# An attention step that issues the next step's scores ahead of the next round's projection

## The chip, the cores and the metric

The kernel runs on one core of a Trainium2 chip. The metric is the device time of one execution in microseconds, as a median of several runs. Below, PE is TensorE, DVE is VectorE, ACT is ScalarE, POOL is GpSimd and SP is the engine that issues most DMAs.

## The reference

One transformer layer on x of 4 x 1024 x 512 in float32: attention, then a routed and a shared feed-forward. What matters here is the attention, with 16 heads of 128 and causal masking:

```
xn     = layernorm(x)
q      = rope(rmsnorm(xn @ wq))                      # per head
latent = xn @ w_kv_down
k      = rmsnorm(concat(rope(latent @ w_k_rope), latent @ w_k_nope))
v      = latent @ wv
p      = softmax(causal(q @ k.T / sqrt(128)))
x      = x + concat_heads(p @ v) @ wo
x      = x + feed_forward(layernorm(x))              # router, 32 experts, top 4, shared expert
```

Products are made in three passes (high by high, high by rest, rest by high) of a split of each float32 operand, which line 40's helper `mm3` issues; lines 43, 44 and 45 are its three matmuls.

## The kernel before

A short stage prepares the weights (wv and wo are multiplied ahead), attention follows, and then the feed-forward's stages. Attention works one batch of 1024 rows after the other and, in it, in 8 rounds of two heads each: 32 rounds in all. A round has 16 steps: step u treats the 128 query rows of tile 7 - u // 2 for head u % 2 of the pair. Its scores are as wide as the causal mask leaves: 1024 columns for u = 0 and 1, then 896, 896, 768, 768 and so on, down to 128 for u = 14 and 15.

The order of the work is written out by hand as lists. `attention_bodies` (line 186) builds, for each kind of round, a list of steps, and a step is a list of items such as `("scores", u + 1, 0)`. TensorE issues the items of a step in the order of the list. The other engines go over the same list, but ACT and DVE pick items out by kind in an order of their own (`of("softmax")`, `of("probs")` and so on), POOL treats only "stats", "normal" and "project", and SP only "project" and the outputs. There are five kinds of rounds: the first, the start of a later batch, the regular one (a loop of 6 in each batch), the end of a batch and the last one; a short tail follows them. A prologue ahead of them has lists of its own.

The items that matter:

- "scores" (line 830, TensorE): q of one tile times k, into one of two score slots in PSUM, then a mask matmul (line 842) that signals the slot as filled. The scores of step n wait until the exponential of step n - 2, which read the same slot, is done (`exp_done`, line 835).
- "softmax": DVE takes the negated row maximum from the slot (line 670), ACT the exponential with the sum of the row (line 573).
- "probs" (line 799): TensorE transposes the probabilities of two steps ago into one of two `turn` banks (line 805); ACT and DVE split them into high and rest (lines 540 and 629), after which the bank is free.
- "project" (line 818): for one tile, q and k of the two heads of the next round: 15 matmuls into one bank of `misc` (two banks, taken in turn by everything that uses `misc`). ACT then forms four sums of squares (line 620), DVE drains the bank (line 674), which frees it, and POOL scales and rotates the rows (lines 511 to 532). ACT does the squares as the last work of a step; DVE does the drain in the next step, behind that step's maximum.
- "turn_qk" (line 773): transposes what a projection gave, several steps later.
- "values" (line 761): the latents times the transposed probabilities, into `misc`.
- "out" and "late_out" (line 808): two products into two uses of `misc`, which DVE adds to the accumulator (line 692).

In a regular round the steps 1, 3, 5, 7, 9, 10, 11 and 12 have one projection each (`project_at`), the steps 4, 8, 13 and 15 have outputs, the steps 2, 6, 10 and 14 have values. In the round that ends a batch the projections stand in the steps 7 to 13 (`late_project_at`), as the next batch's rows must be normalised first. A bank of `misc` is waited for before each use in this way:

```python
def free_bank(*use):
    at = body.misc[use]
    if not static or misc0 + at >= 2:
        pe.wait_ge(misc_free, misc0 + (at - 1))
    return misc[:, (misc_odd + at) % 2, :]
```

Step 4 of a regular round, for example, reads on TensorE: turn_qk 0, the two products of out 1, the transposed probabilities of step 2, the two of late_out 0, the scores of step 5. The second product of out 1 takes the bank that projection 1, in step 3, has used.

Of the kernel before, what the change touches and what calls it, by code (L numbers as in the profile page):

```python
# [185 lines left out]
def attention_bodies():  # L186
    values_at = {GROUP * n + GROUP + 2: n for n in range(GROUPS)}
    outs_at = {8: [7], 13: [5], 15: [3], 16 + 4: [1]}
    late_outs_at = {8: [6], 13: [4], 15: [2], 16 + 4: [0]}
    project_at = {1: [0], 3: [1], 5: [2], 7: [3], 9: [4], 10: [5], 11: [6], 12: [7]}  # L190
    turn_qk_at = {4: [0], 6: [1], 8: [2], 10: [3], 12: [4], 13: [5], 14: [6], 15: [7]}
    stats_at = {0: [0, 1], 1: [2], 2: [3], 3: [4], 4: [5], 5: [6], 6: [7]}
    turn_x_at = {2: [0], 3: [2], 4: [3], 5: [4], 6: [5], 7: [6], 8: [7]}
    last_turn_x_at = {2: [1]}
    lat_at, turn_lat_at = {5: [1], 9: [0]}, {6: [1], 10: [0]}
    late_project_at = {7: [0], 8: [1], 9: [2], 10: [3], 11: [4], 12: [5, 6], 13: [7]}
    late_turn_qk_at = {10: [0], 11: [1], 12: [2], 13: [3], 14: [4, 5], 15: [6, 7]}

    def values(u, after):
        if u < STEPS and u in values_at:  # L200
            return [("values", values_at[u], 0)]
        if after and u + STEPS in values_at:
            return [("values", values_at[u + STEPS], 1)]
        return []

    def outs(u, after, at):
        return [("out", t, 0) for t in at.get(u, [])] + [("out", t, 1) for t in at.get(u + STEPS, []) if after]

    def body(after, heads, fresh, split):
        steps = []  # L210
        for u in range(STEPS):
            step = []
            if fresh:
                step += [("stats", k, 0) for k in stats_at.get(u, [])]
                step += [("normal", k, 0) for k in stats_at.get(u - 1, [])]
                step += [("turn_x", k, 0) for k in turn_x_at.get(u, [])]
            if heads:
                step += [("turn_qk", i, 0) for i in (late_turn_qk_at if fresh else turn_qk_at).get(u, [])]
            step += values(u, after) + outs(u, after, outs_at)
            if u >= 2:  # L220
                step.append(("probs", u - 2, 0))
            elif after:
                step.append(("probs", u - 2 + STEPS, 1))
            if fresh:
                step += [("turn_lat", n, 0) for n in turn_lat_at.get(u, [])]
                step += [("last_turn_x", k, 0) for k in last_turn_x_at.get(u, [])]
                step += [("lat", n, 0) for n in lat_at.get(u, [])]
            step += [("late_" + what, t, back) for what, t, back in outs(u, after, late_outs_at)]
            if heads:
                step += [("project", i, 0) for i in (late_project_at if fresh else project_at).get(u, [])]  # L230
            if split and u == 3:
                step.append(("split_lat", 0, 0))
            step.append(("softmax", u, 0))
            if u + 1 < STEPS:
                step.append(("scores", u + 1, 0))
            elif heads:
                step.append(("scores", 0, -1))
            steps.append(step)
        return Body(steps)

    first_steps = [[("stats", 0, 0), ("stats", 1, 0), ("normal", 0, 0)]]
    for k in range(TB):
        step = [("stats", k + 2, 0)] if k + 2 < TB else []
        step += [("normal", k + 1, 0)] if k + 1 < TB else []
        first_steps.append(step + [("turn_x", k, 0)])
    first_steps.append([("lat", 1, 0), ("project", 0, 0)])
    first_steps.append([("turn_lat", 1, 0), ("lat", 0, 0), ("project", 1, 0)])
    first_steps.append([("turn_lat", 0, 0), ("project", 2, 0)])
    for i in range(TB):
        first_steps.append([("turn_qk", i, 0)] + ([("project", i + 3, 0)] if i + 3 < TB else []))  # L250
    first_steps.append([("scores", 0, -1)])
    tail_steps = []
    for u in range(5):
        step = values(u, True) + outs(u, True, outs_at)
        step += [("probs", u - 2 + STEPS, 1)] if u < 2 else []
        tail_steps.append(step + [("late_" + what, t, back) for what, t, back in outs(u, True, late_outs_at)])
    return (Body(first_steps), body(False, True, False, True), body(True, True, False, True),
            body(True, True, False, False), body(True, True, True, False), body(True, False, False, False),
            Body(tail_steps))

# [1540 lines left out]
```

## Time and profile before

| | |
|---|---|
| time, median of 3 runs (lowest, highest) | 3903.04 us (3902.70, 3904.28) |
| the profiled execution | 3907.04 us, its span 3905.3 us |
| mean granted TensorE clock of that execution | 0.954 |
| TensorE (PE) busy | 3414.8 us, 87% of the span |
| DVE busy | 2212.6 us, 57% |
| ACT busy | 1714.9 us, 44% |
| POOL busy | 1950.4 us, 50% |
| first and last scores | 202.9 and 2533.1 us from the span's start |

A row of a timeline gives the start of an instruction, its duration, engine, line, operation, what it writes and reads, and a count where several were merged; a bracket tells the idle time of the engine just before it and what ended it. Matmuls overlap: the start of the next tells how long one holds the engine, and the modelled end of one is later than that. A row of the list of waits gives the waiting engine, tile and line, the releaser, the time in total, the number of times and the longest. A row of the windows gives, for a stretch, each engine's busy time with its count of instructions, then the granted TensorE clock (1.00 is 2.4 GHz, 0.50 is 1.2 GHz), the DMA's share and GB/s.

### The profile page before, as it was taken

The numbers are of one execution on the slowest core, as the hardware profiler recorded it, in microseconds if no ns is written. First come the engines' busy times: TensorE is split into PE (matmuls) and PEld (weight loads), VectorE is DVE, ScalarE is ACT, GpSimd is POOL, SyncE is SP. The second block draws the span as 40 slices with busy tenths as digits, with TensorE's granted clock in tenths as the row PEclk, the third lists the DMA queues.
The fourth block names the chain that finished last, engine by engine and source line by source line (L and its number), as shares of the span: only waits on it lengthen the run. The fifth ranks groups of instructions, "written<-read, shape, count | busy, mean of one in ns | idle before, by whom it ended". The sixth has DMA issues, their size and how long they took to land. (4 is left out here: it accounts for less than half of the span.)

```text
span 3905.3 us, 67370 instructions
## 1 busy us (share of the span) xinstructions
PE 3414.8 (87%) x19108; PEld 2780.3 (71%) x19109; DVE 2212.6 (57%) x3914; ACT 1714.9 (44%) x5019; POOL 1950.4 (50%) x3171
## 2 busy tenths in 40 slices
PE   2389999799999799999799999959994999999997
PEld 1378888678888688888678888737773777667775
DVE  3266666566676567667567667655553443334343
ACT  3255555355555355555355555423331333333332
POOL 1544445344544454444354454224334777777773
PEclk8699999899999899999899999979997999999999
DMA  7200101021100120011111010022213666666664
GB/s 301 84 16 36 38 35 46 30 76 36 38 33 26 51 76 29 31 38 35 46 68 39 35 38 35 35 103 86 65 54 99 148 158 160 160 159 155 158 130 65
DMA packets 97047, 297.85 MB, mean 76 GB/s; under 512 B 14561, under 2 KB 15074, under 8 KB 91554
## 3 DMA queue, kind: packets, MB, share of 16 engines
q1 hardware_dynamic: 52290, 193.28, 14.1%
q0 software_dynamic: 44640, 103.18, 12.3%
q8 instruction: 52, 0.85, 0.1%
q14 instruction: 65, 0.53, 0.0%
HBM read 208.99 MB, written 87.43 MB: 76 GB/s over the span
## 5 line engine op out<-in xcount | busy, mean ns | idle before, releaser
L540 ACT ACTIVATE at_pT_hi<-at_turn 128x384 fp32r<-128x384 f32 (+3 forms) x768 | 356.2, 491 | 692.9 <-PE at_turn L805 692.5
L629 DVE TENSOR_TENSOR at_pT_lo<-at_turn,at_pT_hi 128x384 fp32r<-128x384 f32 (+3 forms) x768 | 402.5, 551 | 362.4 <-ACT at_pT_hi L540 361.7
L511 POOL TENSOR_TENSOR at_sums_eps<-at_sums,at_att_eps 128x4 f32<-128x4 f32 x256 | 51.6, 201 | 996.6 <-ACT at_squares L620 996.6
L670 DVE TENSOR_REDUCE at_minus_max<-at_slot 128x1 f32<-128x512 f32 (+7 forms) x512 | 383.9, 750 | 262.6 <-PE at_slot L842 262.6
L573 ACT ACTIVATE at_probs<-at_slot,at_minus_max 128x512 f32<-128x512 f32 (+7 forms) x512 | 382.4, 747 | 111.2 <-DVE at_minus_max L670 107.2
L692 DVE SCALAR_TENSOR_TENSOR at_acc<-at_misc,at_row_inv,at_acc 128x512 f32<-128x512 f32 x512 | 382.7, 748 | 41.6 <-PE at_misc L45 12.7
L805 PE MATMUL at_turn<-at_ident,at_probs 128*128 128x128 f32 x2304 | 359.1, 282 | 16.5 <-DVE at_pT_lo L629 7.3
L620 ACT ACTIVATE at_squares<-at_misc 128x128 f32<-128x128 f32 x1024 | 268.3, 278 | 133.0 <-PE at_misc L45 132.5
L43 PE MATMUL at_misc<-at_wqk_hi,at_xT_hi 128*128 128x256 f32 x1024 | 312.2, 305 | 4.1 <-DVE at_latT_lo L629 2.1
L43 PE MATMUL at_misc<-at_wvo_hi,at_oT_hi 128*128 128x512 f32 x512 | 247.8, 484 | 70.4 <-DVE at_qk L674 39.2
L805 PEld LDWEIGHTS at_turn<-at_ident,at_probs 128*128 128x128 f32 x2304 | 271.4, 144 | 51.1 <-DVE at_pT_lo L629 14.4
L525 POOL TENSOR_TENSOR at_turned<-at_qk,at_rope 128x64 f32<-128x64 f32 x1024 | 297.4, 322 | 20.0
L45 PE MATMUL at_misc<-at_wqk_hi,at_xT_lo 128*128 128x256 f32 x1024 | 291.4, 285 | 0.0
L44 PE MATMUL at_misc<-at_wqk_lo,at_xT_hi 128*128 128x256 f32 x1024 | 291.1, 284 | 0.0
L518 POOL TENSOR_TENSOR at_qk<-at_qk,at_rstd 128x512 f32<-128x512 f32 x256 | 266.4, 1040 | 37.9 <-DVE at_qk L674 1.8
L1548 POOL DMA_INDIRECT out<-ex_y,ex_token x160 | 255.3, 1596 | 53.2 <-issue 44.0
L43 PE MATMUL at_slot<-at_qkT_hi 128*128 128x512 f32 (+3 forms) x768 | 272.8, 355 | 6.1 <-ACT at_probs L573 4.6
L43 PE MATMUL ex_gate_up<-ex_w_hi,ex_rowsT_hi 128*128 x640 | 268.5, 420 | 8.2 <-DVE ex_rowsT_lo L1627 2.5
L514 POOL TENSOR_TENSOR at_rstd<-at_sums_eps,at_minus_half 128x4 f32<-128x4 f32 x256 | 260.6, 1018 | 20.0
L44 PE MATMUL at_slot<-at_qkT_lo,at_qkT_hi 128*128 128x512 f32 (+3 forms) x768 | 267.9, 349 | 0.0
L45 PE MATMUL at_slot<-at_qkT_hi,at_qkT_lo 128*128 128x512 f32 (+3 forms) x768 | 266.2, 347 | 0.0
L43 PE MATMUL at_misc<-at_pT_hi,at_lat_hi 128*128 128x512 f32 (+1 forms) x640 | 250.4, 391 | 2.7 <-DVE at_pT_lo L629 2.7
(269 smaller groups left out, 9168.4 us busy)
## 6 DMA issues: line engine op xcount, KB each, us to landing
ex_w_raw<-in_w SPq DMA_DIRECT2D x32, 1536.0 KB, 7.4
at_wqk_hi<-scratch_w_hi SPq DMA_DIRECT2D x33, 640.0 KB, 3.8
at_wqk_lo<-scratch_w_lo SPq DMA_DIRECT2D x33, 640.0 KB, 5.0
at_wvo_hi<-scratch_w_hi SPq DMA_DIRECT2D x32, 512.0 KB, 3.6
at_wvo_lo<-scratch_w_lo SPq DMA_DIRECT2D x32, 512.0 KB, 4.4
pw_raw<-in_attn_w SPq DMA_DIRECT2D x8, 1280.0 KB, 8.4
at_x_in<-in_x SPq DMA_DIRECT2D x32, 256.0 KB, 2.6
at_acc<-in_x SPq DMA_DIRECT2D x16, 512.0 KB, 4.8
```

The costliest lines, as they stand in the source:

```text
L43: pe.matmul(out, a, b, start=start, stop=False)
L44: pe.matmul(out, a, b_rest, start=False, stop=False)
L45: last = pe.matmul(out, a_rest, b, start=False, stop=stop)
L518: nc.gpsimd.tensor_tensor(tile, tile, rstd[:, n, :].unsqueeze(2).to_broadcast([P, 4, DK]), ALU.mult).then_inc(qk_scaled, 1)
L525: nc.gpsimd.tensor_tensor(turned[:, o, 2 * kind:2 * kind + 2], both[:, 2 * kind:2 * kind + 2], rope[:, o, t, kind].unsqueeze(1).to_broadca ...
L540: nc.scalar.activation(dst, src, ACT.Copy).then_inc(signal, 1)
L573: nc.scalar.activation(probs[:, buffer, at:at + width], slot[:, u % 2, 0:width], ACT.Exp, bias=minus_max[:, u % 2:u % 2 + 1], accum_out=ro ...
L620: last = nc.scalar.activation(squares[:, k, :], bank("project", i)[:, k * DK:(k + 1) * DK], ACT.Square, accum_out=sums[:, i, k:k + 1])
L629: nc.vector.tensor_tensor(dst, src, high, ALU.subtract).then_inc(signal, 1)
L670: nc.vector.tensor_reduce(minus_max[:, one], slot[:, u % 2, 0:width], AXIS_X, ALU.max, negate=True).then_inc(max_ready, 1)
L692: nc.vector.scalar_tensor_tensor(out=acc[:, t, :], in0=bank("out", t, h), scalar=row_inv[:, column:column + 1], in1=acc[:, t, :], op0=ALU. ...
L805: last = nc.tensor.transpose(into[:, k - blocks[0], :], probs[:, buffer, at + k * P:at + (k + 1) * P], ident[:])
```

## The change

The items of a projection are put into the step behind the scores of the next step, not ahead of them, in the four kinds of rounds that have heads to project: the first, the start of a batch, the regular one and the end of a batch. The prologue, the last round and the tail are as before.

```diff
@@ in body(after, heads, fresh, split), for each step u
             step += [("late_" + what, t, back) for what, t, back in outs(u, after, late_outs_at)]
-            if heads:
-                step += [("project", i, 0) for i in (late_project_at if fresh else project_at).get(u, [])]
             if split and u == 3:
                 step.append(("split_lat", 0, 0))
             step.append(("softmax", u, 0))
             if u + 1 < STEPS:
                 step.append(("scores", u + 1, 0))
             elif heads:
                 step.append(("scores", 0, -1))
+            if heads:
+                step += [("project", i, 0) for i in (late_project_at if fresh else project_at).get(u, [])]
             steps.append(step)
```

## Rows read from the trace of the kernel before

**Rows 1.** Windows: a stretch of 72 us in the regular rounds.
```profile
486.00:558.00 72.00, 69.63 (x442) 58.63 (x441) 49.14 (x83) 40.74 (x142) 34.31 (x75) 1.00 0.09 33
```
**Rows 2.** The list of waits, of TensorE, whole span.
```profile
PE at_misc L43 <- DVE at_qk L674: 39.2, 88, 1.8
...
PE at_turn L777 <- POOL at_qk L532: 22.8, 10, 3.7
...
PE at_turn L805 <- DVE at_pT_lo L629: 7.3, 29, 0.3
```
**Rows 3.** Timeline of TensorE: step 1 of a regular round, into step 2.
```profile
414.33 0.36 PE L43 MATMUL at_misc<-at_wqk_hi,at_xT_hi 128*128 128x256 f32 x1
...
416.09 0.28 PE L45 MATMUL at_misc<-at_wqk_hi,at_latT_lo 128*128 128x256 f32 x1
416.21 0.39 PE L43 MATMUL at_slot<-at_qkT_hi 128*128 128x512 f32 x1
...
417.43 0.23 PE L842 MATMUL at_slot<-at_mask_b,at_ident_b 128*128 128x128 bf16 x1
417.47 0.48 PE L43 MATMUL at_misc<-at_pT_hi,at_lat_hi 128*128 128x512 f32 x1
```
**Rows 4.** Timeline of ACT at the same place: the end of exp(0).
```profile
415.26 0.19 ACT L573 ACTIVATION_READ_ACCUMULATOR at_probs<-at_slot,at_minus_max 128x1 f32 x1
```
**Rows 5.** Timeline of TensorE: step 1 of the last round, which has no projections.
```profile
2487.06 0.50 PE L43 MATMUL at_slot<-at_qkT_hi 128*128 128x512 f32 x1 [0.85 <-ACT at_probs L573]
...
2488.39 0.23 PE L842 MATMUL at_slot<-at_mask_b,at_ident_b 128*128 128x128 bf16 x1
```
**Rows 6.** Timeline of TensorE: steps 3 and 4 of a regular round.
```profile
423.95 0.28 PE L45 MATMUL at_misc<-at_wqk_hi,at_latT_lo 128*128 128x256 f32 x1
...
425.12 0.23 PE L842 MATMUL at_slot<-at_mask_b,at_ident_b 128*128 128x128 bf16 x1
425.19 0.61 PE L777 MATMUL at_turn<-at_ident,at_qk 128*128 128x128 f32 x4
...
427.00 0.50 PE L43 MATMUL at_misc<-at_wvo_hi,at_oT_hi 128*128 128x512 f32 x1 [0.51 <-DVE at_qk L674]
```
**Rows 7.** Timeline of DVE at the same place.
```profile
425.39 0.96 DVE L670 TENSOR_REDUCE at_minus_max<-at_slot 128x1 f32<-128x768 f32 x1 [0.80 <-PE at_slot L842]
426.26 0.68 DVE L674 TENSOR_TENSOR at_qk<-at_misc,at_norm_rows 128x512 f32<-128x512 f32 x1
```
**Rows 8.** Timeline of TensorE: steps 7 and 8 of a regular round.
```profile
444.56 0.28 PE L45 MATMUL at_misc<-at_wqk_hi,at_latT_lo 128*128 128x256 f32 x1
...
445.38 0.23 PE L842 MATMUL at_slot<-at_mask_b,at_ident_b 128*128 128x128 bf16 x1
...
446.99 0.50 PE L43 MATMUL at_misc<-at_wvo_hi,at_oT_hi 128*128 128x512 f32 x1 [0.23 <-DVE at_qk L674]
```
**Rows 9.** Timeline of DVE at the same place.
```profile
446.25 0.68 DVE L674 TENSOR_TENSOR at_qk<-at_misc,at_norm_rows 128x512 f32<-128x512 f32 x1
```
**Rows 10.** Timeline of TensorE: steps 12 and 13 of a regular round.
```profile
397.05 0.28 PE L45 MATMUL at_misc<-at_wqk_hi,at_latT_lo 128*128 128x256 f32 x1
397.17 0.28 PE L43 MATMUL at_slot<-at_qkT_hi 128*128 128x256 f32 x1
...
397.53 0.23 PE L842 MATMUL at_slot<-at_mask_b,at_ident_b 128*128 128x128 bf16 x1
...
399.37 0.50 PE L43 MATMUL at_misc<-at_wvo_hi,at_oT_hi 128*128 128x512 f32 x1 [0.46 <-DVE at_qk L674]
```
**Rows 11.** Timeline of DVE at the same place.
```profile
398.62 0.69 DVE L674 TENSOR_TENSOR at_qk<-at_misc,at_norm_rows 128x512 f32<-128x512 f32 x1 [0.40 <-ACT at_squares L620]
```
**Rows 12.** Windows: the end of a batch, then the start of the next.
```profile
799.00:810.00 11.00, 10.79 (x52) 8.61 (x53) 6.78 (x10) 4.02 (x10) 0.15 (x1) 0.84 0.33 109
...
813.50:830.00 16.50, 14.42 (x100) 12.55 (x99) 13.99 (x21) 11.00 (x34) 6.46 (x18) 1.00 0.19 60
```
**Rows 13.** Timeline of TensorE in these two stretches: the waits that begin them or lie in them.
```profile
799.21 1.11 PE L777 MATMUL at_turn<-at_ident,at_qk 128*128 128x128 f32 x4 [2.84 <-POOL at_qk L532]
...
821.45 0.50 PE L43 MATMUL at_misc<-at_wvo_hi,at_oT_hi 128*128 128x512 f32 x1 [1.76 <-DVE at_qk L674]
```

## The prediction

> **What bounds the kernel now.** I read the windows first, then the list of TensorE's waits, then the timelines of TensorE, VectorE (DVE) and ScalarE (ACT) over one regular round. In the regular rounds TensorE is the bound: in a stretch of 72 us it is busy 69.6, at the full granted clock, while DVE has 49 and ACT 41 [rows 1]. So an order on TensorE matters only through the waits that it makes or removes. The list of waits [rows 2] holds few: 39.2 us in 88 waits before an output product, released by DVE line 674 (the drain of a projection out of its PSUM bank), 22.8 us on GpSimd's rotation at batch boundaries, 7.3 us on transposed probabilities. The reader should see that the scores, which move, hardly ever make TensorE wait today, and that the projection, which they move past, already does, one step later.
>
> Of the 32 rounds (8 in each of 4 batches) 24 are regular; one begins the kernel's first batch, three begin and three end the others, and one, without projections, is the last of all. Eight of a regular round's sixteen steps hold a projection: 1, 3, 5, 7, 9, 10, 11, 12. Three of them (3, 7, 12) stand ahead of an output step (4, 8, 13), whose second product reuses the bank of that projection; these are the 88 waits.
>
> **What the change does to the queues.** Only TensorE's list is reordered. ACT, DVE and GpSimd pick their work by kind, so their order stays, and the numbering of PSUM banks stays, as scores take no such bank. SP issues the same loads in the same order; its load of the next wqk follows projection 7 by half a microsecond more and is wanted a round later. Nothing is added or removed; the cost lies in waits and in pipeline fill.
>
> **Part 1: scores(2) meet a wait in step 1.** Scores(u+1) reuse the score slot of scores(u-1) and wait until ACT has exponentiated it. Steps 0 and 1 hold little but scores on TensorE, so exp(0) is late. Today projection 0 starts at 414.33, its last matmul at 416.09, and the scores follow at 416.21 without a wait [rows 3], because exp(0) ended at 415.26 + 0.19 = 415.45 meanwhile [rows 4]. The projection is that wait's cover, and the change takes it away: the scores would be asked for at 414.33 and start at about 415.50, which is 1.17 us lost. The last round has no projections and shows this order: scores(2) wait 0.85 us on exp(0) [rows 5]; its bracket is shorter, since it counts only from the modelled end of the transpose before. Behind the waiting scores stands projection 0, then all of TensorE.
>
> Two sizes of fill belong here. The 896-wide scores take 1.22 us (416.21 to 417.43) right behind a projection [rows 3], and 1.33 when they are first after a transpose [rows 5]: +0.10, taking nothing of it for the wait. The next matmul starts 0.04 after the mask matmul where a product follows [rows 3], 0.07 where a transpose does [rows 6]: -0.03. So step 2 starts at 415.50 + 1.33 + 0.04 + 1.88 (the projection, 414.33 to 416.21) = 418.75 instead of 417.47; its first product no longer pays the 0.09 or so of fill behind the mask: **+1.19 us** a round. Bounds: 0 (exp(0) in time after all) and 1.3.
>
> **Part 2: the drain before an output step.** After its last matmul a projection needs ACT's four sums of squares, then DVE's drain. At step 13 the last matmul starts at 397.05 [rows 10] and the drain at 398.62 [rows 11]: 1.57 us, and TensorE's second product starts 0.75 after that, at 399.37, having waited. Today the scores run in these 1.57 us; afterwards they stand ahead of the projection and cover nothing. The last matmul comes later by the scores' stretch plus 0.10 + 0.04.
> - Step 13: scores 397.17 to 397.53, 0.36 [rows 10]; +0.14 is 0.50, and the drain follows the squares today already: **+0.50**.
> - Step 8: the scores' stretch is 445.38 - 444.56 - 0.12 = 0.70 [rows 8]; the last matmul moves from 444.56 to 445.40, the drain to 446.97 instead of 446.25 [rows 9]: **+0.72**.
> - Step 4: the stretch is 425.12 - 423.95 - 0.12 = 1.05 [rows 6]; the last matmul moves to 425.14, the drain to 426.71. Today the drain starts at 426.26, because it stands behind the maximum of the 768-wide scores in DVE's queue (425.39, 0.96 us) [rows 7]; this gate vanishes, but that of the squares comes later than it: **+0.45**.
> TensorE had waited in all three, so nothing absorbs these. Bounds: 0, if some of the wait were idle room I don't see, and the whole stretches, 0.50 + 0.84 + 1.19 = 2.53 in place of 1.67.
>
> **Part 3: fill in the other projection steps.** Steps 5, 9, 10 and 11 end in no such wait: 0.10 - 0.03 = 0.07 each, **+0.28**. Bounds 0 and 0.4. Their scores find their slot free, as exp(u-1) is about a whole long step old.
>
> **The sum.** A regular round: 1.19 + 0.50 + 0.72 + 0.45 + 0.28 = 3.14; 24 of them 75.4. The three rounds that start a later batch have no gain or loss at step 4, where ACT and DVE are held by the split of the latents and TensorE waits 1.76 us for the drain already [rows 13]: 3 x 2.69 = 8.1. The very first round has neither the output step 4 nor the transposes ahead of step 1: 0.72 + 0.50 + 0.28 = 1.5. In the three rounds that end a batch GpSimd's rotations gate TensorE at the end (the 22.8 us [rows 2], part of them in the prologue); their chain starts later by a 384-wide stretch, between 0.36 and 0.70, plus 0.14, say 0.8 with some fill: 2.4, bounds 0 and 4. The last round has no projections and no change, nor has anything behind attention. Together 87 us on the profiled execution's 3907.04 us (its span is 3905.3; it lies 0.1% over the median of 3903.04): 3903 + 87 = **3990 us**, 2.2% slower.
>
> **Rivals.**
> - **The clock falls.** A round would have four waits of about 0.9 us by their brackets where it has three of 0.2 to 0.5 [rows 6, 8, 10]. If they lowered the granted clock once a round: the stretch behind a wait of 2.84 us [rows 13] shows a mean of 0.84 over 11 us [rows 12], that is 3.5 us at 1.2 instead of 2.4 GHz, 1.8 us lost; 27 rounds make 48, so about 4038. Against it: after the wait of 1.76 us the clock stays at 1.00 [rows 12, 13], and so it does in the regular stretch with its shorter ones [rows 1]. The Trainium skill (TensorE: Matmul & The Clock Gate, "A second HAM failure mode: psum-queue depth-cycling") says that short idle spells of TensorE between groups of matmuls, if they recur often enough, set its clock swinging between the two levels; by that rule the time would be the 4038, and the trace so far speaks against it. Chance 0.09.
> - **Only one of the two waits grows.** Without Part 1 it is 3990 - 27 x 1.19 = 3958; with Part 1 and half of Part 2, about 3968. For it: Part 1 hangs on an arrival 1.1 us ahead of exp(0); against it: the last round shows just that. Chance 0.09.
> - **The early maximum pays (faster).** DVE's maximum runs under the projection and leaves the drain's way; place: steps 4 and 8. It decides by the chain from last matmul to drain: a gain needs less than 2.31 - 1.19 = 1.12 us at step 4, 1.69 - 0.84 = 0.85 at step 8, 1.57 - 0.50 = 1.07 at step 13, and it is 1.57 because four squares on ACT follow the projection's last matmul. If they were out of the way, the 39.2 us of waits would go: 3864 without the wait of Part 1 (chance 0.04), and with its 32 us 3896, no change (0.04).
> - **The change does nothing.** Each engine runs its own list, so TensorE can't take the projection first while the scores wait; that is in the case of no change above.
>
> **How the numbers follow.** The forecast has 0.74, with 3965 to 4010 of its own. The range leaves out the rival on the clock and the unchanged or faster cases and takes in the lone-wait ones: 3948 to 4015. A measurement of this kernel can tell about 0.2% from no change: slower 0.92, same 0.04, faster 0.04.
>
> **What the next profile would show.** Step 1: a wait of the scores on ACT line 573, about 0.85 by bracket, in some 27 rounds (about 23 us in the list of waits). Line 674's 39.2 us grow to about 39.2 + 24 x 1.67 + 4 x 1.22, some 84. A regular round is 3.1 us longer, with the clock at 1.00. DVE's idle time ahead of its maxima hardly changes the end. The forecast is wrong if the scores of step 1 start at once behind the transpose, if the drain at steps 4, 8 or 13 starts no later after the start of its step than now, or if the granted clock dips inside regular rounds.

## The result, and the profile after

| | before | after |
|---|---|---|
| time, median (lowest, highest) | 3902.87 us (3902.52, 3904.28), 4 runs | 3992.96 us (3988.58, 3998.57), 4 runs |
| ratio, with 95% interval | | 1.0231 (1.0213 to 1.0249) |
| the profiled execution's span | 3905.3 us | 3987.7 us |
| TensorE busy | 3414.8 us, 87% | 3437.6 us, 86% |

The change makes the kernel 2.3% slower. The forecast was 3990 us. The instructions are the same in number. TensorE is busy for 23 us more, most of it in the regular rounds, one of which has 66.4 us of busy time before and 67.3 after: a matmul ahead of a wait counts as busy up to its modelled end, so a new wait adds to the busy time as well. The rest of the 82 us by which the span grew is idle time. From its first to its last mask matmul attention takes 2414.0 us, 86.1 more than before (2327.9); the stretch ahead of it is 4.2 us shorter in the trace after, and nothing in it was changed. The list of waits of TensorE, whole span, after (to be read beside [rows 2]):

```profile
PE at_misc L43 <- DVE at_qk L674: 71.5, 89, 1.7
...
PE at_slot L43 <- ACT at_probs L573: 29.6, 32, 1.2
PE at_misc L43 <- DVE at_oT_lo L629: 26.0, 30, 1.4
PE at_turn L777 <- POOL at_qk L532: 25.0, 10, 3.6
...
PE at_turn L805 <- DVE at_pT_lo L629: 8.9, 29, 0.5
```

Two lines grew by more than 4 us: the second product of an output, waiting for the drain of a projection, from 39.2 to 71.5 us, and the scores waiting for an exponential, which before were this line of the same list:

```profile
PE at_slot L43 <- ACT at_probs L573: 4.6, 5, 1.2
```

That is 25 us more in 27 more waits, one in each of the 24 regular rounds and of the three that start a batch. Together the two lines grew by 57 us. The timeline of TensorE after, in order of time: the output steps 4, 8 and 13 of one round (beside [rows 6, 8, 10]); step 1 of the next round and its way into step 2 (beside [rows 3] and [rows 5]); that round's step 4, and its steps 12 and 13:

```profile
432.19 0.50 PE L43 MATMUL at_misc<-at_wvo_hi,at_oT_hi 128*128 128x512 f32 x1 [0.90 <-DVE at_qk L674]
...
452.96 0.50 PE L43 MATMUL at_misc<-at_wvo_hi,at_oT_hi 128*128 128x512 f32 x1 [0.90 <-DVE at_qk L674]
...
474.74 0.50 PE L43 MATMUL at_misc<-at_wvo_hi,at_oT_hi 128*128 128x512 f32 x1 [0.55 <-DVE at_qk L674]
...
489.64 0.28 PE L805 MATMUL at_turn<-at_ident,at_probs 128*128 128x128 f32 x1
490.85 0.50 PE L43 MATMUL at_slot<-at_qkT_hi 128*128 128x512 f32 x1 [0.93 <-ACT at_probs L573]
...
492.18 0.23 PE L842 MATMUL at_slot<-at_mask_b,at_ident_b 128*128 128x128 bf16 x1
492.22 0.37 PE L43 MATMUL at_misc<-at_wqk_hi,at_xT_hi 128*128 128x256 f32 x1
...
493.98 0.28 PE L45 MATMUL at_misc<-at_wqk_hi,at_latT_lo 128*128 128x256 f32 x1
494.10 0.40 PE L43 MATMUL at_misc<-at_pT_hi,at_lat_hi 128*128 128x512 f32 x1
...
504.04 0.50 PE L43 MATMUL at_misc<-at_wvo_hi,at_oT_hi 128*128 128x512 f32 x1 [0.90 <-DVE at_qk L674]
...
544.29 0.28 PE L45 MATMUL at_misc<-at_wqk_hi,at_latT_lo 128*128 128x256 f32 x1
...
544.70 0.66 PE L777 MATMUL at_turn<-at_ident,at_qk 128*128 128x128 f32 x4
```

Scores(2) start at 490.85, 1.21 us behind the transpose that precedes them. ACT's timeline after has exp(0) ending just ahead of that, at 490.61 + 0.19 = 490.80:

```profile
490.61 0.19 ACT L573 ACTIVATION_READ_ACCUMULATOR at_probs<-at_slot,at_minus_max 128x1 f32 x1
```

The projection follows the mask matmul after 0.04 us, where it used to do its work under this wait. The rows with releaser L674 mark the output steps 4, 8, 13 and again 4. Beside [rows 6] and [rows 10], the same marks of before, steps 4 and 8 of one round:

```profile
358.21 0.50 PE L43 MATMUL at_misc<-at_wvo_hi,at_oT_hi 128*128 128x512 f32 x1 [0.51 <-DVE at_qk L674]
...
378.22 0.50 PE L43 MATMUL at_misc<-at_wvo_hi,at_oT_hi 128*128 128x512 f32 x1 [0.23 <-DVE at_qk L674]
```

| stretch of a regular round | before | after | longer | forecast |
|---|---|---|---|---|
| step 4 to step 8 | 358.21 to 378.22, 20.01 | 432.19 to 452.96, 20.77 | 0.76 | 0.79 |
| step 8 to step 13 | 378.22 to 399.37, 21.15 | 452.96 to 474.74, 21.78 | 0.63 | 0.71 |
| step 13 to the next step 4 | 399.37 to 427.00, 27.63 | 474.74 to 504.04, 29.30 | 1.67 | 1.64 |
| round | 68.79 | 71.85 | 3.06 | 3.14 |

24 rounds make 73 of the 86 us by which attention grew. DVE's timeline after shows why the drain comes late (beside [rows 7] and [rows 11]): the maximum of step 4, then its drain; the drain of step 13.

```profile
501.10 0.94 DVE L670 TENSOR_REDUCE at_minus_max<-at_slot 128x1 f32<-128x768 f32 x1
503.29 0.69 DVE L674 TENSOR_TENSOR at_qk<-at_misc,at_norm_rows 128x512 f32<-128x512 f32 x1 [1.25 <-ACT at_squares L620]
...
545.86 0.69 DVE L674 TENSOR_TENSOR at_qk<-at_misc,at_norm_rows 128x512 f32<-128x512 f32 x1 [0.95 <-ACT at_squares L620]
```

The maximum is early, as the change wants it, and DVE then stands idle for 1.25 us until ACT has the squares. The granted clock in the same stretch of regular rounds as in [rows 1] stays at 1.00, while TensorE's busy time falls from 69.63 to 67.47 us:

```profile
486.00:558.00 72.00, 67.47 (x421) 56.45 (x421) 47.16 (x82) 38.18 (x132) 32.17 (x72) 1.00 0.09 33
```

### The profile page after: what moved, and what is told of

The parts are those of the page before. It is cut to its first block and busy times, and to the rows that moved or that the text cites. A ratio compares the mean times of both kernels' runs of the same rounds, so it can differ in the third digit from the quotient of the medians.

```text
span 3987.7 us, 67370 instructions
## 1 busy us (share of the span) xinstructions
PE 3437.6 (86%) x19108; PEld 2793.1 (70%) x19109; DVE 2201.8 (55%) x3914; ACT 1710.7 (43%) x5019; POOL 1953.4 (49%) x3171
## 5 line engine op out<-in xcount | busy, mean ns | idle before, releaser
L674 DVE TENSOR_TENSOR at_qk<-at_misc,at_norm_rows 128x512 f32<-128x512 f32 x256 | 177.0, 691 | 379.2 <-ACT at_squares L620 379.2
L805 PE MATMUL at_turn<-at_ident,at_probs 128*128 128x128 f32 x2304 | 358.5, 281 | 18.4 <-DVE at_pT_lo L629 8.9
L43 PE MATMUL at_misc<-at_wvo_hi,at_oT_hi 128*128 128x512 f32 x512 | 249.2, 487 | 99.5 <-DVE at_qk L674 71.5
L43 PE MATMUL at_slot<-at_qkT_hi 128*128 128x512 f32 (+3 forms) x768 | 294.8, 384 | 31.0 <-ACT at_probs L573 29.6
L805 PEld LDWEIGHTS at_turn<-at_ident,at_probs 128*128 128x128 f32 x2304 | 272.2, 144 | 52.9 <-DVE at_pT_lo L629 18.4
```

What stands on the lines that cost most here:

```text
L43: pe.matmul(out, a, b, start=start, stop=False)
L805: last = nc.tensor.transpose(into[:, k - blocks[0], :], probs[:, buffer, at + k * P:at + (k + 1) * P], ident[:])
```

## Experiments: the change undone part by part

Ratios are against the kernel before on the same chip, whose median there was 3904.8 to 3907.2 us with single runs from 3901.8 to 3914.4; so ratios are compared, not medians. In each of the first four runs one line chooses the steps in which the projection keeps its old place ahead of the scores (`fresh` is true in the rounds that end a batch; `every` stands here for all steps):

```diff
+            ahead = () if fresh else (1,)               # first run: the steps with the old order
+            ahead = () if fresh else (3, 7, 12)         # second
+            ahead = every if fresh else (1, 3, 7, 12)   # third
+            ahead = () if fresh else every              # fourth
+            if heads and u in ahead: step += [("project", ...)]
             step.append(("softmax", u, 0))
             ... scores ...
-            if heads: step += [("project", ...)]
+            if heads and u not in ahead: step += [("project", ...)]
```

**Old order in step 1 alone.**

> The changed kernel, with the old order in step 1 alone (projection 0 ahead of scores(2) in the first, starting and regular rounds); all else stays changed. My theory: the wait of scores(2) on exp(0) goes from 27 rounds, and 27 x 1.21 = 33 us with it: about 3958 us from 3990 to 3993, and the list of waits shows at_slot <- at_probs line 573 back at some 5 us from 29.6. Rival 1 (the wait only moves: what is saved in step 1 is waited for again at the drain of step 4 or at the transposes of step 3): 3985 to 3993. Rival 2 (the drains carry all of the loss): no change, 3990.

Measured: 1.0142 (1.0127 to 1.0158), 0.89% or 35 us less than after; in the trace attention is 33.6 us shorter than after. The wait is gone, and none takes its place:

```profile
PE at_misc L43 <- DVE at_qk L677: 71.5, 89, 1.7
...
PE at_slot L43 <- ACT at_probs L576: 4.6, 5, 1.2
```

The drains' 71.5 us stand as in after. Both rivals fall.

**Old order in steps 3, 7 and 12 alone.**

> The changed kernel, with the old order in steps 3, 7 and 12 alone, the steps ahead of an output step. My theory: the drain is covered by the scores again; 24 x (0.45 + 0.72 + 0.50) + 4 x 1.22 = 45 us come back: about 3946 us; line 674's waits fall from 71.5 to about 39 us. Rival 1 (POOL's rotation for turn_qk 5, which the trace of after shows as a new wait of about 0.3 us in step 13, sets that step by itself): 45 - 24 x 0.3 = 38, about 3953. Rival 2 (step 1 carries the loss): 3985 to 3993.

Measured: 1.0114 (1.0099 to 1.0129), 1.17% or 46 us less than after by the ratios, and 41.3 us in attention by the traces. A regular round, from one scores' wait to the next, is 558.56 - 488.26 = 70.30 us, 1.58 less than after's 562.73 - 490.85 = 71.88. My theory has 45 us and 1.67, the first rival 38 us and 1.37: most of the drains' price is shown, and the rival's wait is a part of it. Waits of TensorE in this run:

```profile
PE at_turn L780 <- POOL at_qk L535: 34.1, 38, 3.5
...
PE at_slot L43 <- ACT at_probs L576: 29.6, 32, 1.2
PE at_misc L43 <- DVE at_qk L677: 28.8, 65, 1.8
PE at_misc L43 <- DVE at_oT_lo L632: 14.3, 30, 1.4
```

The line of the drain falls further than I had expected, to 28.8 us. In step 13 the drain's wait leaves the list: turn_qk 5, ahead of the output, starts only 0.13 us behind the end of POOL's rotation (540.97, and 540.52 + 0.32), so less of the drain's chain is left to wait for. And 28 waits on POOL's rotation are new, of turn_qk 7 in step 15 (0.34 us in that round), while the wait of out 3 behind it (at_oT_lo) halves: TensorE waits for POOL at a place where it would have waited a moment later anyway.

**The new order in steps 5, 9, 10 and 11 alone**, on the kernel before:

> The kernel before, with the new order in steps 5, 9, 10 and 11 alone, where I see only pipeline fill: first scores behind a transpose 0.10 more, mask followed by a projection 0.03 less. My theory: 28 x 4 x 0.07 = 8 us, about 3911. Rival 1 (nothing: fill is hidden): 3903. Rival 2 (POOL's chain of rotations starts later and holds turn_qk 5 or 7 as well): 28 x 0.3 more, about 3919. Rival 3 (the early maximum pays where no output step follows): under 3900.

Measured: 1.0015 (1.0006 to 1.0024), 2 to 9 us. My 8 us lie in the interval; 0, a gain and the second rival's 16 us don't. The second rival's waits are there all the same, 27 more on POOL's rotation, in step 15, where the wait of out 3 halves as in the run before. This is a net of fill and of waits that trade places (the drain's line at 27.4 us, POOL's at 30.6), so it doesn't show fill by itself.

**The new order at the ends of batches alone**, on the kernel before:

> The kernel before, with the new order only in the three rounds that end a batch. My theory: POOL's chain starts 0.8 us later in each, 2.4 us in all: 3905. Rival (scores taken first fill TensorE's waits for a free bank ahead of projections 1 and 7, 0.49 and 0.16 us by the trace, and less is lost to the clock there): 3899 to 3903; what the span of after lacks against the sum of its rounds, some 4 us, would be here.

Measured: 1.0009 (1.0000 to 1.0018). The interval holds my 2.4 us and excludes a gain. The waits of TensorE from 640 to 830 us, where one batch ends, have the term that I had put at 0.8 us: before,

```profile
PE at_turn L777 <- POOL at_qk L532: 2.8, 1, 2.8
```

and in this run

```profile
PE at_turn L780 <- POOL at_qk L535: 3.6, 1, 3.6
```

The four parts add up: (1.0231 - 1.0142) + (1.0231 - 1.0114) + 0.0015 + 0.0009 = 0.0230, against 0.0231 for the whole. Each ratio has an interval of 0.001 to 0.002 to either side, so an agreement to 0.0001 is luck; the growth of attention by the traces adds up too, 33.6 + 41.3 + 6.4 + 3.4 = 84.7 us against 86.1.

## Experiments: what the waits wait for

**Another cover for step 1.** The changed kernel, with projection 0 in step 0:

```diff
-    project_at = {1: [0], 3: [1], ...
+    project_at = {0: [0], 3: [1], ...
```

> The changed kernel, with projection 0 of the first, starting and regular rounds moved from step 1 to step 0, behind scores(1): another cover for the wait of scores(2) on exp(0), the order of the change kept in all steps. My theory (what was lost in step 1 is the cover, not the place of the projection as such): scores(2) don't wait, as TensorE comes 1.9 us later than in after; but on ACT the four squares now stand ahead of exp(1) and of the split of the last transposes, so up to 0.6 us a round may come back at the values of step 2. 27 x (0.6 to 1.2) = 16 to 32 us less than after: a ratio to before of 1.015 to 1.019, from 1.023; at_slot <- at_probs line 573 falls from 29.6 to some 5 us. Rival (the wait of scores(2) is due to ACT being late by itself, whatever lies ahead): no change, 1.023.

Measured: 1.0184 (1.0169 to 1.0200). By the brackets the scores' wait is gone, and nearly all of it, 24 of 25 us, is back at the values of step 2, where the first line below had 2.7 us before and after; the transposes' 8.9 us (line 805 of after) fall to 0.3. In time the run gains less than the first one did, 18 us against 35 by the ratios, 13 against 34 in attention:

```profile
PE at_misc L43 <- DVE at_pT_lo L632: 26.6, 30, 1.1
...
PE at_slot L43 <- ACT at_probs L576: 4.8, 6, 1.2
```

So the place of the projection in step 1 isn't what counts, as in step 0 it covers exp(0) too. But a projection brings four squares along, and ACT's timeline has them ahead of the split of the transposes and of exp(1).

**A shorter chain from projection to drain.** The changed kernel; the squares are taken over 32 of 128 columns, so that the norms and all that follows have other values.

```diff
-  nc.scalar.activation(squares[:, k, :], bank(...)[:, k * DK:(k + 1) * DK], ACT.Square, ...)
+  nc.scalar.activation(squares[:, k, 0:32], bank(...)[:, k * DK:k * DK + 32], ACT.Square, ...)
```

> The changed kernel, with ACT's four sums of squares taken over 32 of the 128 columns of each head (the row norms come out wrong; nothing else is left out). It shortens the chain from a projection's last matmul to its drain, 1.57 us, by 4 x 0.07 = 0.27 us as I estimate it from 0.28 us for 128 columns. My theory (the drain chain is what the output steps wait for): 0.27 us less in steps 4, 8 and 13 each, 24 x 0.8 + 4 x 0.5 = 21 us less than after, a ratio of about 1.018; line 674's waits fall from 71.5 to some 52 us. Rival (DVE's place in its queue, not ACT, sets the drain): no change.

Measured: 1.0111 (1.0095 to 1.0126), 1.2% or 47 us less than after, twice the forecast. The line of the drain fell by 18.4 us, as expected:

```profile
PE at_misc L43 <- DVE at_qk L677: 53.1, 89, 1.7
```

The steps of a regular round, by the timelines, tell the rest. The output product of step 4 comes at 426.09 and that of the next round's at 496.70 here, so a round is 70.61 us, 1.24 less than after. 0.32 each come from steps 4 and 8. A further 0.30 is the wait of step 3's transposes, 0.30 in after and gone here: exp(2) stood behind the squares of projection 0. And about 0.3 lies ahead of step 13, where POOL's rotation starts with the sums. 24 x 1.24 is 30 us; by the traces attention as a whole is 37.3 us shorter than after, so some 7 lie in the first round and at the starts and ends of batches. The spans differ by 41.6 us; most of what attention leaves of that, 3.8 us, lies behind attention, where the feed-forward may route other rows. The rest of the 47 lies between the profiled executions and the medians.

**DVE's own order.** The kernel before; in steps 4 and 8 DVE drains the projection ahead of the maximum.

```diff
-  maximum(); drain()
+  if u in (4, 8): drain(); maximum()
+  else:           maximum(); drain()
```

> The kernel before, with TensorE's order as it was, and DVE taking the drain of the projection ahead of the maximum in steps 4 and 8 (no other step). My theory (in step 4 the drain stands behind the maximum today, the squares being ready 0.7 us earlier; in step 8 by 0.1): 24 x (0.66 + 0.11), and up to 0.75 in each of the four rounds with the split of the latents: 18 to 22 us faster, about 0.995 of before; line 674's waits fall from 39.2 to some 23 us. Rival (the later maximum delays exp(4) and with it the transposes of step 4, so a new wait takes its place): 1.000.

Measured: 1.0037 (1.0023 to 1.0051), slower. I was wrong, and the rival, with 1.000, nearer but too lenient. The drain's waits fell further than I had thought, but the maximum then stood ahead of the split of qk's transposes and of the two additions, and the late outputs wait for the banks that these free:

```profile
PE at_misc L43 <- DVE at_qk L679: 17.6, 34, 0.9
PE at_misc L43 <- DVE at_acc L699: 11.7, 44, 0.6
```

The second of these lines was 3.7 us before, so by the brackets the run should have been faster. Most of the loss stands in no bracket: a matmul that starts a little late lies under the modelled end of the one before. The starts in one round show it. In step 4 the output comes 0.66 us earlier and the late outputs behind it 0.78 later, in step 8 the output 0.11 earlier and the late output 0.59 later, together 0.60 us a round; the marks of two rounds (448.41 to 517.81, 69.40 us, against 68.79) agree, and 24 x 0.60 is the 14 us measured.

**More cover behind the projection.** The same, and in steps 7 and 12 TensorE takes the projection ahead of the transposes.

```diff
+  early = heads and not fresh and u in (7, 12)
+  if early: step += [("project", ...)]
   step.append(("probs", u - 2, 0))
```

> As the run with the drain ahead of the maximum in steps 4 and 8, and besides, in steps 7 and 12, TensorE takes the projection ahead of the transposes of the probabilities: the opposite move to the change, with more cover behind the projection. My theory: in step 13 the drain comes up to 0.2 us earlier (ACT has the split and an exponential ahead of the squares, so not the whole 0.24 of the transposes), in step 8 up to 0.2: 24 x 0.3 = 7 us less than that run, about 0.993 of before. Rival (ACT takes the squares last in a step, so an earlier projection brings nothing, and the transposes come 1.9 us later): 0.995 to 1.000.

Measured: 1.0182 (1.0168 to 1.0196), against 1.0037 for its base. I was wrong, and the rival too lenient. In the part of ACT's timeline that belongs to step 7 the squares follow the split of the transposes and an exponential, so they start no earlier by the projection's being early:

```profile
450.33 0.87 ACT L543 ACTIVATE at_pT_hi<-at_turn 128x384 fp32r<-128x384 f32 x2 [2.19 <-PE at_turn L815]
451.09 0.80 ACT L576 ACTIVATE at_probs<-at_slot,at_minus_max 128x640 f32<-128x640 f32 x1
...
451.86 0.29 ACT L623 ACTIVATE at_squares<-at_misc 128x128 f32<-128x128 f32 x1
```

TensorE had sent the projection's last product 2.2 us ahead of that, at 449.68, and the transposes that ACT needs first came behind it. The drain's line is 65.5 us in this run.

## Experiments: projections away from the output steps

If only the bank mattered, projections 1, 3 and 7 could stand a step earlier, and nothing would wait for their drains.

```diff
-    project_at = {1: [0], 3: [1], 5: [2], 7: [3], 9: [4], 10: [5], 11: [6], 12: [7]}
+    project_at = {1: [0], 2: [1], 5: [2], 6: [3], 9: [4], 10: [5], 11: [6], 12: [7]}     # first run
+    project_at = {1: [0], 2: [1], 5: [2], 6: [3], 9: [4], 10: [5], 11: [6, 7]}           # second and third
```

> The kernel before, in its order, with projection 1 in step 2 instead of 3 and projection 3 in step 6 instead of 7 (first, starting and regular rounds), so that neither stands in the step ahead of an output step. My theory (the second product of an output waits for the whole chain from the projection's last matmul to its drain, 1.57 us and 0.75 more, and a projection a step earlier is drained long before): steps 4 and 8 lose their waits of 0.6 and 0.3 us: 24 x 0.9 + 3 x 1.9 + 2 = 29 us faster, about 0.9925 of before; line 674's waits fall from 39.2 to some 12 us. Rival (ACT and DVE, which have the values of steps 2 and 6 as well, get the squares and the drain in between, so the transposes wait instead): 0.997 to 1.003.

Measured: 1.0016 (1.0007 to 1.0025). My 0.9925 was wrong, the rival right. The drain's line fell nearly as forecast, and another came; before, line 777 waits for POOL alone:

```profile
PE at_turn L777 <- DVE at_pT_lo L629: 26.9, 56, 0.6
...
PE at_misc L43 <- DVE at_qk L674: 15.8, 34, 0.8
```

> As the run with projections 1 and 3 a step earlier, and projection 7 in step 11, behind projection 6, instead of step 12. My theory: step 13 loses its wait of 0.5 us as well, 28 x 0.5 = 14 us less than that run, about 0.989 of before; line 674's waits nearly vanish. Rival (POOL's chain of rotations, which runs without a gap from projection 5 on, and the bank that projection 7 needs from projection 5, take it back): no better than the other run.

Measured: 1.0089 (1.0073 to 1.0104). My 0.989 was wrong; the rival has the sign. The drain's line is down to 3.0 us, and turn_qk waits for the split of the transposes ahead of it, and for that of the probabilities as in the run above; the additions, at 3.7 us before, are waited for as well:

```profile
PE at_turn L777 <- DVE at_qkT_lo L629: 31.5, 28, 1.2
...
PE at_turn L777 <- DVE at_pT_lo L629: 26.8, 56, 0.6
...
PE at_misc L43 <- DVE at_acc L692: 15.4, 46, 0.5
```

Against the kernel before, these three lines grew by 31.5, 26.8 and 11.7 us while the drain's fell by 36.2; the medians differ by 33.7 us.

> The changed kernel with its projections 1, 3 and 7 in steps 2, 6 and 11, as in the run before this one: the change applied to a plan in which no projection stands ahead of an output step. My theory (of the 90 us, 33 are step 1's wait, some 8 to 12 fill, 2 to 4 the batch ends and the rest the drains): against the unchanged order on the same plan the change costs 43 to 49 us, 1.1 to 1.25%, not 2.3%; at_slot <- at_probs line 573 stays at some 29 us, line 674's waits are below 10. Rival 1 (the drains' loss comes back as another wait, as it did when DVE's order was changed): 2% or more. Rival 2 (step 1's wait is hidden elsewhere): under 0.5%.

Measured: 1.0291 (1.0277 to 1.0305); over the same plan in the old order that is 1.0291 / 1.0089 = 1.020. My 1.1 to 1.25% was wrong, the first rival right. The two lines of the transposes grew as the drain's line does in after, by 21 and 9 us:

```profile
PE at_turn L777 <- DVE at_pT_lo L629: 47.9, 56, 1.1
PE at_turn L777 <- DVE at_qkT_lo L629: 40.5, 28, 1.5
PE at_slot L43 <- ACT at_probs L573: 29.6, 32, 1.2
```

So the price of the drains isn't tied to the bank of the output. My reading is that a projection starts a chain on ACT and DVE, 1.57 us to the drain and 0.69 for the drain itself, that stands in their queues ahead of the next step's splits and additions; scores behind the projection are TensorE's own work meanwhile, whoever is waited for afterwards. The run with the short squares bears it out, as a shorter chain took time from the drains' waits and from a transposes' wait; that the waits of these last runs would shrink with it is not shown. No run beats the kernel before.

## Why the prediction was right

- **The bound.** The time went into waits of TensorE, with the same work: 82 us of span for 23 more of busy time. The forecast's 87 us all lie in attention, which grew by 86.1 in the traces. The medians differ by 90 us and the profiled executions by 82, so that 3990 lies within 3 us of 3993 is in part luck.
- **Part 1, the wait of step 1.** Forecast a wait of 1.17 us after the projection's old start, which is 1.20 behind the transpose at 414.30, and 1.19 a round; the scores start 1.21 behind the transpose, last 1.33 (1.33 forecast), the projection follows after 0.04 (0.04) and lasts 1.88 (1.88). 25 us by brackets in 27 rounds (23 in 27). Undone, it gives 35 us by the ratios and 33.6 in attention, where 27 x 1.19 is 32.
- **Part 2, the drains.** The drain follows the last matmul of step 12 by 545.86 - 544.29 = 1.57 us, as before. Undone, the three steps give 46 us by the ratios and 41.3 in attention, where the sum had 24 x 1.67 + 4 x 1.22 = 45. Its reading at step 13 was incomplete: there the brackets are 0.55, not 0.9, and line 674 came to 71.5 us, not 84. turn_qk 5 should have started 0.12 behind the projection, at 544.41, and started at 544.70, as POOL's rotation of projection 5 ended only at 544.58:

```profile
544.25 0.33 POOL L532 TENSOR_TENSOR at_qk<-at_turned 128x64 f32<-128x64 f32 x1
```

  The drain comes when it comes, so these 0.29 us are taken from the wait behind; the time was right, and its division between two releasers was not. The prediction looked at POOL's chain only at the ends of batches. In a regular round POOL works without a gap from projection 5 on, its rotations come 4.36 us apart (line 532 starts at 544.25, 548.61 and 552.97), and turn_qk 5 and 7 follow it by 0.12 and 0.13 us.
- **Part 3, fill, and the ends of batches.** 8 us and 2.4 forecast; 2 to 9 and 0 to 7 measured in runs of their own. The first is a net of fill and waits. In step 5, where no wait lies between, the timelines have the 0.07: from the output's second product in step 4 to turn_qk 1 in step 6 it is 427.00 to 434.68 before and 504.04 to 511.79 after, 7.68 and 7.75 us. For steps 9 to 11 it isn't shown alone.
- **The clock.** The rival gave 4038 us. In the stretch above, five waits of 0.53 to 0.93 us and one of 0.30 leave the granted clock at 1.00, the level of 2.4 GHz. The Trainium skill (TensorE: Matmul & The Clock Gate, "A second HAM failure mode: psum-queue depth-cycling") describes short, frequent idle spells between groups of matmuls as a cause of a swinging clock; the regular rounds of after do not show that here. The prediction's count of waits left out one: a round had a fourth long wait before, of out 3 in step 15 (0.94 us at 407.69), which speaks against this rival too. Its list also left out the longest line, which the change leaves nearly as it was (106.9 us after).

```profile
PE at_turn L783 <- POOL at_xn L504: 108.3, 23, 22.9
...
PE at_misc L43 <- DVE at_oT_lo L629: 28.7, 30, 1.4
```

- **The early maximum.** It pays nothing: DVE idles 1.25 us behind it at step 4. The run with the drain ahead of the maximum shows that where the maximum did gate the drain, putting it behind moves the wait to the late outputs and adds to it.

What the forecast had as the cause of Part 2, the shared bank, was too narrow: the last three runs show that it names the place where the wait lands, while another plan pays about as much (2.0%) at other places.

## What to carry to other kernels

Where an in-order engine feeds others, work that starts a chain elsewhere (here a projection, with its squares and drain) wants work behind it that covers the chain: scores behind a projection did that here. It isn't a rule for every order, as a projection ahead of the transposes as well was 1.4% slower than without that, the transposes being wanted sooner. So count the chain from its last instruction to the release (1.57 us here) and compare it with what the engine still has to do. Before moving work ahead of other work, look for a wait that the other was hiding: in this kernel the round without projections already showed it, at the same place (0.85 us, against 0.93). And a wait removed from one line of the list is gained only if the next thing that the same queues deliver isn't late as well.

## What the runs showed that I had not expected

- Moving projections away from the output steps, which took the drain's line from 39.2 to 3.0 us, made the kernel 0.9% slower, above all by a wait of 1.1 us for a transposes' split in 28 rounds and waits of about 0.4 and 0.6 us a round for another split.
- Four squares that are 0.08 us shorter each (278 and 198 ns; the distance from the last matmul to the drain falls from 1.57 to 1.26 us) gave back about half of the change's loss, 47 of 90 us by the ratios and 37 of 86 in attention, through four waits, only two of which the list puts down to the drain.
- The changed kernel's four runs scatter from 3988.6 to 3998.6 us, against 3902.5 to 3904.3 beside them. That the change does this isn't shown: the kernel before scatters from 3901.8 to 3914.4 in the experiments. In attention both traces have half-clock stretches only in its first 30 us and around the ends of batches, with a mean clock of 0.98 in both; in the 200 us ahead of attention the means are 0.76 before and 0.64 after. What makes the scatter stays open.
